# State-space mixer on one core: y products on 64 x 64 quarters of the array, tokens interleaved, squares summed earlier, scans in odd slots

**Profile.** One profiled execution on the slowest core, in us unless ns is written; L12 is line 12 of the kernel. 1 busy time (PEld: TensorE's weight loads), 2 busy tenths in 40 slices (PEclk: granted clock), 3 DMA queues, 4 the chain that ended last, 5 costly groups with the idle time before them and its releaser, 6 DMA issues.

```text
span 1858.8 us, 31486 instructions
## 1 busy us (share of the span) xinstructions
PE 1759.0 (95%) x11072; PEld 1380.7 (74%) x11072; DVE 1382.0 (74%) x1756; ACT 1096.2 (59%) x1611; POOL 587.3 (32%) x420
## 2 busy tenths in 40 slices
PE   6896789999999999999999999999999999889998
PEld 3445667777787777777777777777778787668887
DVE  6896587877777777777777777777877777648774
ACT  6864456666667666666576766666666667542111
POOL 0001233343334343434344434343343434300000
PEclk9997899999999999999999999999999999999999
DMA  7313233333324242433334334333332334321000
GB/s 177 84 24 121 79 97 103 91 102 91 102 91 110 85 134 81 122 91 101 103 93 147 114 85 129 89 105 102 91 102 91 102 91 116 98 86 42 11 11 17
DMA packets 100239, 172.45 MB, mean 93 GB/s; under 512 B 15152, under 2 KB 48176, under 8 KB 99936
## 3 DMA queue, kind: packets, MB, share of 16 engines
q1 hardware_dynamic: 99616, 169.73, 31.6%
q0 software_dynamic: 576, 2.10, 0.3%
HBM read 152.37 MB, written 2.62 MB: 83 GB/s over the span
## 4 chain that ended last, share of the span: by engine, by line
PE 77%; DVE 11%; issue 5%; ACT 3%; POOL 2%; DMA 1%; SPq 0%; DVEq 0%; POOLq 0%; ACTq 0%
PE ps_O L509 8%; PE ps_O L510 8%; PE ps_O L511 8%; PE ps_Y L620 7%; PE ps_X L509 7%; PE ps_X L511 6%; PE ps_X L510 6%; PE ps_G L511 6%; PE ps_G L509 6%; PE ps_G L510 5%; PE ps_T L605 2%; DVE acc L1309 2%; DVE gl L1112 2%; DVE fall L1331 1%; DVE mk L1151 1%
## 5 line engine op out<-in xcount | busy, mean ns | idle before, releaser
L461 POOL TENSOR_TENSOR wl_<-wraw,wh 128x512 fp32r<-128x512 f32 x256 | 370.7, 1469 | 406.4 <-ACT wh L839 406.4
L473 POOL TENSOR_TENSOR gacc<-gacc,gsq 128x512 f32<-128x512 f32 x112 | 172.6, 1541 | 538.2 <-ACT gsq L1019 538.2
L1266 DVE SCALAR_TENSOR_TENSOR xc<-ps_X,wo,xc 128x496 f32<-128x496 f32 (+2 forms) x384 | 275.4, 717 | 63.6 <-ACT xc L970 54.1
L509 PE MATMUL ps_X<-xh,wh 128*128 128x512 f32 x512 | 217.0, 424 | 12.6 <-DVE xc L1266 12.6
L509 PE MATMUL ps_O<-woh,gh 128*128 128x512 f32 x512 | 204.2, 399 | 25.9 <-DVE gl L1112 15.9
L1016 ACT ACTIVATE gh<-gg 128x512 fp32r<-128x512 f32 x128 | 80.6, 630 | 228.6 <-DVE gg L1286 228.6
L509 PE MATMUL ps_G<-xh,wh 128*128 128x512 f32 x512 | 210.6, 411 | 0.0
L511 PE MATMUL ps_X<-xh,wl_ 128*128 128x512 f32 x512 | 204.1, 399 | 0.0
L510 PE MATMUL ps_X<-xl,wh 128*128 128x512 f32 x512 | 203.4, 397 | 0.0
L510 PE MATMUL ps_O<-wol,gh 128*128 128x512 f32 x512 | 201.1, 393 | 0.0
L511 PE MATMUL ps_G<-xh,wl_ 128*128 128x512 f32 x512 | 200.8, 392 | 0.0
(11 more groups left out here) (303 smaller groups left out, 3633.3 us busy)
## 6 DMA issues: line engine op xcount, KB each, us to landing
wraw<-in_w_raw SPq DMA_DIRECT2D x130, 512.0 KB, 3.6
wo<-in_w_out SPq DMA_DIRECT2D x130, 259.5 KB, 3.7
da_rows<-row_store SPq DMA_DIRECT2D x256, 64.0 KB, 3.2
bd<-sco SPq DMA_DIRECT2D x256, 64.0 KB, 2.0
wbc<-in_w_bc SPq DMA_DIRECT2D x17, 517.0 KB, 6.0
xr<-in_x_cols SPq DMA_DIRECT2D x32, 256.0 KB, 6.2
stage<-in_w SPq DMA_DIRECT2D x4, 896.0 KB, 5.0
stage<-in_w2t SPq DMA_DIRECT2D x4, 896.0 KB, 5.3
```

Of the source, the lines that this page charges most:

```text
L461: nc.gpsimd.tensor_tensor(wl_[:, b1, cols], wraw[:, b1, cols], wh[:, b1, cols].bitcast(F32), ALU.subtract).then_inc(wl_done, 1)
L473: nc.gpsimd.tensor_tensor(gacc[:, :], gacc[:, :], src, ALU.add).then_inc(gacc_done, 1)
L509: pe.matmul(dst, sh, mh, start=(start and i == 0), stop=False)
L1266: ins = nc.vector.scalar_tensor_tensor(out=d[:, :, k:], in0=src[:, :, :L - k], scalar=w[:, CK - 1 - k:CK - k], in1=d[:, :, k:], op0=ALU.mu ...
```

**Old kernel.**

- median of 3 runs: 1861.62 us (1860.42 to 1861.7)
- profiled execution: its time, its span: 1860.69 us, 1858.8 us
- PE busy: 1759.0 us (95%), 11072 instructions
- PEld (weight loads) busy: 1380.7 us (74%)
- DVE / ACT / POOL busy: 1382.0 / 1096.2 / 587.3 us
- mean granted clock: 0.986
- chain that ended last: PE 77%, DVE 11%, issue 5%, ACT 3%
- y products, L620: 2048 records, 140.9 us busy, mean 280 ns

**Computes.**

```python
proj = input_states @ in_proj_w.T                      # gate, x|B|C, dt
xBC = silu(conv1d_causal(xBC, 4 taps) + conv_b)
dt = softplus(dt + dt_bias); cum = cumsum(dt * A)
scores = einsum('bcihn,bcjhn->bcijh', Cc, Bc) * exp(cum_i - cum_j) * tril * dt_j
y = einsum('bcijh,bcjhp->bcihp', scores, xc) + D * x
g = y * silu(gate)
var = mean(g*g over the 1024 channels of a group)
out = (g * rsqrt(var + EPS) * norm_w) @ out_w.T
```

**Patch.** The 512 tokens of a half are laid interleaved on the free axis (column = 4 x position + tile), so that a tile is every fourth column. `bd` shrinks from four blocks of columns to two. Each y product of 128 rows becomes two of 64 rows and 64 columns; the two row halves write to two banks, `ps_T` and `ps_Y`, now one tensor. The sums of squares move from the end of slot 1 to the place ahead of the output products and write to `ps_T`. The waits of the y products are set ahead of the last matmul of the block before them. On VectorE the scans go from the even slots to the end of the odd slots (the group's first one to slot 0, ahead of the y product), the loads of their rows likewise, and the variance is read ahead of the y product of slot 1. On GpSimd the root comes ahead of the sum of slot 1.

```diff
-        bd = mx("bd", [P, NB, HT * PH * L])
+        bd = mx("bd", [P, 2, HT * PH * L])
...
+        pT, pY = ps["TY"][:, 0:512], ps["TY"][:, 512:1024]
+        y_parts = (pT, pY)
+        y_both = ps["TY"][:, :].rearrange("p (r m) -> p r m", r=2)[:, :, 0:HALF // 2]
...
+        def tile_cols(ap, j):
+            return ap.rearrange("p (c j) -> p c j", j=HT)[:, :, j]
...
-                        sp.dma_start(bd[at, q, :], sco[at, :]).then_inc(bd_in, 16)
+                        sp.dma_start(bd[at, q % 2, :], sco[at, :]).then_inc(bd_in, 16)
...
-                    if s % 2 == 0 and not (is_at(g, 0) and s == 0):
+                    if s == 0 and not is_at(g, 0):
...
-                        load_rows(s // 2)
+                        load_rows(0)
...
+                    if s % 2 and s < SLOTS - 1:
+                        load_rows((s + 1) // 2)
...
+                    if s == 1 and not is_at(g, 0):
+                        root(g)
                     pool.wait_ge(gsq_done, n)
...
-                    if s == 1 and not is_at(g, 0):
-                        root(g)
...
                 for i, (sh, sl, mh, ml) in enumerate(terms):
                     pe.matmul(dst, sh, mh, start=(start and i == 0), stop=False)
                     pe.matmul(dst, sh, ml, start=False, stop=False)
+                    if ahead and i == len(terms) - 1:
+                        ahead()
                     mm = pe.matmul(dst, sl, mh, start=False, stop=(stop and i == len(terms) - 1))
...
-                            mm = pe.transpose(pT[:, j * P:(j + 1) * P], xs[:, b1, j * P:(j + 1) * P], ident[:, :])
+                            mm = pe.transpose(pT[:, j * P:(j + 1) * P], tile_cols(xs[:, b1, :], j), ident[:, :])
...
-                                mm = pe.matmul(pY[e * HP:(e + 1) * HP, j * P:(j + 1) * P],
-                                               xt[:, b1, j, e * HP:(e + 1) * HP], bd[:, :, at:at + L],
-                                               start=True, stop=True)
+                                for r in range(2):
+                                    own_rows = slice(r * HALF_P, (r + 1) * HALF_P)
+                                    mm = pe.matmul(
+                                        tile_cols(y_parts[r][e * HP:(e + 1) * HP, 0:HALF // 2], j),
+                                        xt[own_rows, b1, j, e * HP:(e + 1) * HP], bd[own_rows, :, at:at + L],
+                                        start=True, stop=True)
...
-                            at = slice(j * P, (j + 1) * P)
-                            mm = three(pO[j][:, :], [(gh[:, b0, at], gl[:, b0, at], woh[:, b0, :], wol[:, b0, :])],
-                                       start=(c == 0), stop=(c == SLOTS - 1))
+                            mm = three(pO[j][:, :], [(tile_cols(gh[:, b0, :], j), tile_cols(gl[:, b0, :], j), woh[:, b0, :], wol[:, b0, :])],
+                                       start=(c == 0), stop=(c == SLOTS - 1), ahead=ahead if j == HT - 1 else None)
...
-                            mm = pe.matmul(pG[:, j:j + 1], gacc[:, j * P:(j + 1) * P], ones[:, 0:1],
+                            mm = pe.matmul(pT[:, j:j + 1], tile_cols(gacc[:, :], j), ones[:, 0:1],
...
                             gate_projection()
+                            if s == 1 and not first:
+                                square_sums()
...
                         if lag2:
-                            out_products()
+                            out_products(ahead=y_waits if own else None)
...
                         if not first:
+                            sum_falls(0)
                             y_and_gate(s, n)
...
-                    if s and s % 2 == 0:
-                        sum_falls(s // 2)
...
+                    if s == 1 and not first:
+                        take_variance()
...
                     if s > 0:
                         y_and_gate(s, n)
...
                         if not first:
-                            sum_falls(0)
                             scores(0)
-                    if s == 1 and not first:
-                        take_variance()
                     if not (first and s < 1):
                         g_low(s, n)
+                    if s % 2 and s < SLOTS - 1:
+                        sum_falls((s + 1) // 2)
```

More of the change, by code:

```diff
@@ L71 @@
 PH = 2 * HEADS
+HALF_P = P // 2
 PIECES = 8
@@ L229, in build @@
         row_store = nc.dram_tensor("row_store", (2 * GROUPS * PAIRS, PH, NB, HT * L), F32).ap()
-        ps = {n: ctx.enter_context(nc.psum_tensor("ps_" + n, [P, 512], F32))
-              for n in ("X", "G", "T", "Y", "O0", "O1", "O2", "O3")}
-        pX, pG, pT, pY = ps["X"], ps["G"], ps["T"], ps["Y"]
+        ps = {n: ctx.enter_context(nc.psum_tensor("ps_" + n, [P, w], F32))
+              for n, w in (("X", 512), ("G", 512), ("TY", 1024), ("O0", 512), ("O1", 512), ("O2", 512), ("O3", 512))}
+        pX, pG = ps["X"], ps["G"]
+        pT, pY = ps["TY"][:, 0:512], ps["TY"][:, 512:1024]
+        y_parts = (pT, pY)
+        y_both = ps["TY"][:, :].rearrange("p (r m) -> p r m", r=2)[:, :, 0:HALF // 2]
         pO = [ps[f"O{j}"] for j in range(HT)]
@@ L301, in is_at @@
             return isinstance(g, int) and g == value
+        def tile_cols(ap, j):
+            return ap.rearrange("p (c j) -> p c j", j=HT)[:, :, j]
         def seqs(ap):
-            return ap.rearrange("p (b t) -> p b t", t=L)
+            return ap.rearrange("p (q m) -> p q m", q=NB)
         def piece(i):
@@ L379, in spread_scores @@
                         at = slice(q * L, (q + 1) * L)
-                        sp.dma_start(bd[at, q, :], sco[at, :]).then_inc(bd_in, 16)
+                        sp.dma_start(bd[at, q % 2, :], sco[at, :]).then_inc(bd_in, 16)
                 for s in range(SLOTS):
                     n = g * SLOTS + s
-                    if s % 2 == 0 and not (is_at(g, 0) and s == 0):
-                        if is_at(g, GROUPS) and s == 0:
+                    if s == 0 and not is_at(g, 0):
+                        if is_at(g, GROUPS):
                             sp.wait_ge(dat_out, 32)
-                        load_rows(s // 2)
+                        load_rows(0)
                     wait(sp, wl_done, 2 * n + 1)
@@ L504, in _, with three @@
         def _(pe):
-            def three(dst, terms, start=True, stop=True):
+            def three(dst, terms, start=True, stop=True, ahead=None):
                 for i, (sh, sl, mh, ml) in enumerate(terms):
@@ L510, in three, with project @@
                     pe.matmul(dst, sh, ml, start=False, stop=False)
+                    if ahead and i == len(terms) - 1:
+                        ahead()
                     mm = pe.matmul(dst, sl, mh, start=False, stop=(stop and i == len(terms) - 1))
                 return mm
-            def project(dst, hi, lo, half):
+            def project(dst, hi, lo, half, ahead=None):
                 tok = slice(half * HALF, (half + 1) * HALF)
                 return three(dst[:, :], [(hi[:, k * P:(k + 1) * P], lo[:, k * P:(k + 1) * P],
-                                          xh[:, k, tok], xl[:, k, tok]) for k in range(K)])
+                                          xh[:, k, tok], xl[:, k, tok]) for k in range(K)], ahead=ahead)
             def dt_projection(half):
@@ L521, in dt_projection @@
                 for j in range(HT):
-                    at = (half * HT + j) * P
+                    tok = slice(half * HALF, (half + 1) * HALF)
                     mm = three(pT[:, j * H:(j + 1) * H],
-                               [(xh[:, k, at:at + P], xl[:, k, at:at + P], wdh[:, k * H:(k + 1) * H],
+                               [(tile_cols(xh[:, k, tok], j), tile_cols(xl[:, k, tok], j), wdh[:, k * H:(k + 1) * H],
                                  wdl[:, k * H:(k + 1) * H]) for k in range(K)])
@@ L573, in c_proj @@
                         wait(pe, gate_done, SLOTS * g)
-                        project(pG, wbh[:, HID:2 * HID], wbl[:, HID:2 * HID], half).then_inc(bc_proj, 1)
+                        project(pG, wbh[:, HID:2 * HID], wbl[:, HID:2 * HID], half,
+                                ahead=y_waits if lag1 else None).then_inc(bc_proj, 1)
                     def x_projection():
@@ L588, in gate_projection @@
                             pe.wait_ge(gate_done, n)
-                        if s == 2:
-                            wait(pe, var_read, g)
                         pe.wait_ge(wl_done, 2 * n + 1)
@@ L595, in turn_x @@
                         pe.wait_ge(xs_done, n)
+                        wait(pe, y2_done, n - 1)
+                        if s == 2:
+                            wait(pe, var_read, g)
                         if first and s == 1:
@@ L604, in turn_x, with y_waits @@
                         for j in range(HT):
-                            mm = pe.transpose(pT[:, j * P:(j + 1) * P], xs[:, b1, j * P:(j + 1) * P], ident[:, :])
+                            mm = pe.transpose(pT[:, j * P:(j + 1) * P], tile_cols(xs[:, b1, :], j), ident[:, :])
```

(49 more changed lines are left out.)

**Predicted.** TensorE was taken to set the pace in the steady part. 1861.6 - 6 (order) - 13 (waits ahead) = 1843 us; a one-in-four chance of part of the quarters' overlap moved it to 1838 us, range 1785 to 1900.

**After the run.** Change in run time: +2.0%.

The changed kernel takes 1898.22 us (median of 4 runs, 1893.84 to 1901.19) against 1861.66 us: 1.0196 times as long, interval 1.0174 to 1.0218, so 36.6 us slower.

A forecast was written before the change was run, and what follows sets the result against it.

The forecast's parts named there:

- Y products on quarters: TensorE's y products: 32 records at 27 ns each, 0.86 us a slot as now, weight loads overlapping; term about zero.
- all four at once: All four array quarters stream y products together: 0.43 us a slot, 55 us saved; part of this overlap, one chance in four.
- The way to slower that was named: The y products' 32 weight loads go one after another at 56 ns: 1.78 us instead of 1.03, 96 us more, about 1940 us.
- The wait for the evacuation: TensorE's 0.66 us wait for ps_O stays: variance ready earlier, but the 1.22 us scan stands right ahead of the 2.73 us evacuation.
- The wait for gl: TensorE's 0.39 us wait for gl goes, since the scan leaves its way.
- the order: New order of work, with switch overhead around the moved sums: 0.4 us in each of 15 groups, 6 us saved.
- Waits taken ahead: Waits ahead of the last product let the weight load begin during it: 0.1 us in 128 slots, 13 us saved.

**Why the prediction was wrong.**

The forecast was 1838 us, faster; the time was 1898 us. From the 1860.7 us of the kernel before the runs lead to it step by step: the new order without the early scan of slot 1, -17.1 us; the y products on quarters, -48.9 us; the interleaving, +53.3 us; the scan of slot 1 ahead of the evacuation, +50.2 us; together +37.5 us. Main causes of the slower time are thus two that cost about 50 us each: TensorE's weight loads from every fourth column, and the scan put between the gate's low part and the evacuation of `ps_O`. Without both the kernel takes 1794.7 us, 3.5% less than before. The shares hold for this order of steps: taken out of the changed kernel alone, the interleaving is worth 39.2 us.

- **Y products on quarters: forecast about zero, measured -48.9 us.** The step that failed: the two records of one matmul share a quarter and run in order, so a new record comes every 27 ns (54 ns before, with twice the columns) and the block stays as long. Measured: 32 records in a block of 0.70 us, the last of them 0.23 us long, so (0.70 - 0.23)/31 = 15 ns from one to the next, and 1.03 us down to 0.63 for the block. Half the columns alone would give the 27 ns; the step from 27 to 15 came with the split of the rows, so records of different quarters do run beside each other, and the loads too: 32 weight loads in 0.56 us. The forecast had named all four at once, at 55 us saved, and gave a part of it one chance in four. The Trainium skill, page "TensorEngine Tiling (Array Packing)", section "Key Properties", states that different tiles can load weights and multiply in parallel; the trace agrees. The way to slower that was named, loads of the quarters one after another at 56 ns each, therefore did not come.
- **Interleaving: no term in the sum, measured +53.3 us.** This is the step that was left out: only the place of the tiles' columns was seen, not that `gh`, `gl`, `gacc`, `xs`, `bct` and, in the projections of dt, `xh` are weights read with a step of four elements. Such a load of 128 float32 columns takes 0.23 us instead of 0.11. Where the matmul beside it is short this shows in full: score products from 0.81 us without interleaving to 1.67 with it, sums of squares from 0.81 to 1.66 us, each once a group. The sums of squares read nothing else with a step, so it is the weights. In the output products, whose matmuls are 0.228 us apart, it shows as 0.235 us, 0.1 us a slot. So 14 groups x (86.6 - 83.7) = 41 us come. Up to the end of the first group 9.7 us more are lost, most of it in the dt projections, where two blocks of 48 matmuls each take 11.0 us instead of 5.3, the first partly in place of a wait of 4.35 us for VectorE. In the profiled executions, 50.8 us apart, these two are the whole. The Trainium skill, page "Advanced Engine Details and Errata", section "SBUF Cachelines", has lines of 16 bytes and a penalty when each access meets another line; four float32 elements are 16 bytes, and the doubled load times agree. The transposes, whose weights `xs` have the same step, lost only 0.04 us in four records, and no run here shows why. The Trainium skill, the same page, section "PSUM Cachelines", says that non-contiguous patterns slow matmuls much; here the y block took 0.70 us with its writes four elements apart and 0.69 us with adjacent ones, so for 64-column writes the measurement decides against it.
- **The wait for the evacuation: forecast to stay at 0.66 us, measured 2.5 us in the mean, 37.5 us in all.** The forecast saw that the scan would stand ahead of the evacuation, and mis-sized it. It left out the DMA of the scan's rows, which in slot 1 is issued behind that slot's weights: VectorE waited 1.7 us for them in the mean, and with the rows loaded first the kernel took 20.9 us less. In that run the wait was still 1.5 us, since the scan took 2.08 us where the forecast had 1.22: it started just behind an operation of GpSimd. An estimate from the two: with the rows in time and a scan of 1.22 us the wait would be 1.5 - 0.86 = 0.64 us, the forecast's 0.66. And TensorE lost more than the idle time: behind the 4.31 us wait its matmuls came 0.43 us apart, not 0.23, for 2.7 us at a granted clock of 0.50 (1.2 GHz). With this one scan back in slot 2 the whole loss was gone.
- **The wait for gl: forecast gone, gone.** After the first group no output product waits for `gl`. Slot 1's sums of squares ahead of the output products did no harm by themselves. With the new order alone, the scan of slot 1 left out of it, a group takes 86.77 us instead of 88.64; 1.3 of these 1.9 us are two waits that are gone, 0.65 us for `gl` in the mean and 0.66 for the evacuation. The forecast had 0.4 us a group, 6 us in all, for the order; this order won about 26 us in 14 groups and gave back some in the first.
- **Waits taken ahead: forecast 13 us, measured none.** From the last output product's start to the first y record it was 0.32 us before and 0.33 us after (medians), and with the waits ahead but the old y products the slot stayed at 9.93 us. The 0.35 us in which the loader idled gave TensorE nothing.
- **The first group was not priced.** With the new order alone it ends 9.6 us later than before (the next group's score products end at 298.5 us, not 288.9). Of this 1.9 us stand there before its dt projection begins (143.9 us, not 142.0). The trace also shows a new wait in it, 5.3 us ahead of the last output product of slot 6, until ScalarE has read the turned dt; the changed kernel needs this wait for the bank that its y products share with the turned dt, and has it too (5.1 us). No run separates this wait from the lower clock around it. With the new order alone the row is:

```profile
267.83 0.77 PE L525 MATMUL ps_O<-woh,gl 128*128 128x512 f32 x1 [5.30 <-ACT dat L1031]
```

**What to carry to other kernels.**

Look at every operand that a new layout gives a step, and first at the weights of TensorE: a step of 16 bytes doubled the load, and here this was as dear as the quartering was good. Before an operation moves on an in-order engine, list what it waits for, its DMA too, and what stands behind it in the slot it moves to; one scan ahead of an evacuation cost 50 us. Two losses that both feed one wait cover each other, so undo them together as well as singly: 50 and 39 us alone were 103 us together.

**What the runs showed of the hardware that was not expected.**

- Float32 matmuls of 64 rows, 64 weights and 64 columns on four quarters follow each other every 15 ns, weight load included, where 128 x 64 with 128 columns on two halves took 54 ns.
- The transposes, whose weights `xs` have the step too, lost little: four records 0.64 us instead of 0.60.
- For the scan on VectorE it counts whether GpSimd is at work when it starts. Of the changed kernel's 64 scans, the 34 at whose start an operation of GpSimd had more than 0.1 us still to run took 1.61 to 2.32 us; the other 30 took 1.21 to 1.23, also the nine during which an operation of GpSimd began.
- A new order moves such meetings to other operations: on VectorE the low parts of the output weights (`wol`) went from 1173 to 1298 ns in the mean and those of the gated values (`gl`) from 833 to 704, though nothing in them was changed. That GpSimd is the reason is likely and was not tested.
